# A graph network kernel: degrees in two parts, setup sums in half precision, keys of the next group made in the fourth round

## The diff under test

Six things are done. (1) The sums over windows use half-precision operands, `O16` and matrices that hold 0, 1 or -1; the zeroing matmuls are dropped, a total falls out of the same matmuls, and the second set of matmuls no longer reads the first's result. (2) Steps of the setup stand in another order: `EKEY` comes after the row gathers are asked for, constants before the gathers' end, the gate rows before the first group, the maximum over `XABS` after them; the loop bounds are loaded earlier. (3) VectorE makes a group's next keys after the first tile of the fourth round (it was after the second), and TensorE transposes them ahead of the fourth round (it was inside it). (4) The degree row is moved in two parts: that of 22 chunks once 69 sets of windows are copied, and that of 3 chunks at the end. (5) The two half-precision parts of the first operand are made from x with one scale per row, the upper part by ScalarE and the lower by VectorE. (6) The last stage has three output buffers.

```diff
-        ONEF = ...; TRI = pre(9825, WP, WP); STEP = ...; CORNER = ...     # F32
+        TRI, SAME, LATER, CORNER = (pre(9825 + 64 * i, 64, WP).bitcast(F16)[:, 0:WP] for i in range(4))
+        U3 = [*U2, RX]
+        FORE = START[NB - 1]                                              # 22 chunks
+        DEGR = [at(O_AG, FORE * P, F16, NC), at(28000, (NC - FORE) * P, F16, NC)]
...
 # setup, TensorE
-            pe.matmul(ps[4][0:WP, 0:WT + 1], ZZ[:, 0:WP], ZZ[:, 0:WT + 1], start=True, stop=False, skip_group_check=True)
             pe.wait_ge(S["cnt_ready"], 1)
-            for t in range(1, WT):
-                pe.matmul(ps[4][0:WP, t:WT], ONEF, CNT[:, 0:WT - t], start=False, stop=False, skip_group_check=True)
-            pe.matmul(ps[4][0:WP, 0:WT], TRI, CNT, start=False, stop=True, skip_group_check=True)
-            for t in range(WT):
-                i = pe.matmul(ps[4][0:WP, WT:WT + 1], ONEF, CNT[:, t:t + 1], start=False, stop=t == WT - 1,
+            pe.matmul(ps[4][0:WP, 0:WT + 1], TRI, CNTH[:, 0:WT + 1], start=True, stop=False, skip_group_check=True)
+            for t in range(1, WT + 1):
+                i = pe.matmul(ps[4][0:WP, t:WT + 1], O16[0:WP, 0:WP], CNTH[:, 0:WT + 1 - t], start=False, stop=t == WT,
                               skip_group_check=True)
...
 # setup, VectorE
-            dve.wait_ge(S["chunks_ready"], 1)
-            dve.scalar_tensor_tensor(EKEY[:, :, 1], ECH, -float(P), EDG[:, :, 1], ALU.mult, ALU.add)
-            dve.scalar_tensor_tensor(EKEY[:, :, 0], EDG[:, :, 0], float(NC), ECH, ALU.mult, ALU.add).then_inc(S["ekey_ready"], 1)
             dve.wait_ge(S["first_mm"], 1)
             dve.tensor_scalar(FIX, ps[5][0:WP, 0:WT], float(EC - 1), None, ALU.min).then_inc(S["rows_asked"], 1)
...
+            (EKEY, as above)
...
+            step(dve.tensor_scalar(CNTH[:, 0:WT], CNT, 1.0, None, ALU.max), "cnt_ready")
+            step(dve.tensor_tensor(VS[:, 1, :], FF, CNTH[:, 0:WT], ALU.add), "first_ready")
...
 # build
-                hot(g * GB + 3, 0, RB // 2)
+                hot(g * GB + 3, 0, 1)
                 keys_of(g + 1)
-                hot(g * GB + 3, RB // 2)
+                hot(g * GB + 3, 1)
                 turned_of(g + 1)
...
-                add_up(g * GB + 3, g + 1)
+                turn_keys(g + 1)
+                add_up(g * GB + 3)
...
 # degrees, SyncE and TensorE
+            sp.wait_ge(S["win_kept"], -(-FORE * P // (QW * W)))
+            sp.dma_start(DEGR[0], ATX[P:P + 1, :, 0:FORE * P]).then_inc(S["deg_in0"], 16)
             sp.wait_ge(S["win_kept"], NQ)
-            sp.dma_start(DEGR, counts[P:P + 1, 0:NC * N]).then_inc(S["deg_in"], 16)
+            sp.dma_start(DEGR[1], ATX[P:P + 1, :, FORE * P:N]).then_inc(S["deg_in1"], 16)
...
+            for h, (f, l) in enumerate(((0, FORE), (FORE, NC))):
+                pe.wait_ge(S[f"deg_in{h}"], 16)
+                for c in range(f, l):
+                    i = pe.matmul(ps[7 - h][0:P, c:c + 1], DEGR[h][:, (c - f) * P:(c - f + 1) * P], ones[0:NC, 0:1],
+                                  start=True, stop=True)
+                i.then_inc(S["deg_mm"], 1)
...
 # ScalarE: before the loop over windows
+            act.wait_ge(S["sums_done"], 1)
+            act.activation(sq, sq, ACT.Sqrt).then_inc(S["bounds_root"], 1)
 # ScalarE: degrees and upper parts
+            def upper(blocks):
+                for b in blocks:
+                    for c in range(START[b], START[b] + chunks_of(b)):
+                        i = act.activation(PA[0][:, c, :], XALL[:, c, :], ACT.Copy, scale=dsc[:, c:c + 1])
+                    i.then_inc(S["upper_done"], 1)
...
+            for h, cs in enumerate((slice(0, FORE), slice(FORE, NC))):
+                if h:
+                    upper(range(NB - 1))
+                act.wait_ge(S["deg_plus"], h + 1)
+                act.activation(sd[:, cs], sd[:, cs], ACT.Sqrt).then_inc(S["deg_root"], 1)
+                act.wait_ge(S["dsc_ready"], h + 1)
+            upper((NB - 1,))
 # VectorE: lower parts
+            def lower(b):
+                wait("upper_done", b + 1)
+                for c in range(START[b], START[b] + chunks_of(b)):
+                    i = dve.scalar_tensor_tensor(PA[1][:, c, :], XALL[:, c, :], dsc[:, c:c + 1], PA[0][:, c, :],
+                                                 ALU.mult, ALU.subtract)
+                i.then_inc(S["parts_done"], 1)
...
 # last stage
-                u, t = U2[b % 2][:, 0:m, :], T[:, 0:m, :]
-                if b >= 2:
-                    wait(f"out_stored{b % 2}", val(f"out_stored{b % 2}", s, b - 2))
+                u, t = U3[b % 3][:, 0:m, :], T[:, 0:m, :]
+                if b >= 3:
+                    wait(f"out_stored{b % 3}", val(f"out_stored{b % 3}", s, b - 3))
```

More of the change, by code:

```diff
@@ L115, in build @@
         small = {}
-        for name, cnt in (("dinv", NC), ("s1", NC), ("sd", NC), ("mv", 2 * CPB), ("rs", CPB), ("ab", 1),
+        for name, cnt in (("dinv", NC), ("s1", NC), ("sd", NC), ("dsc", NC), ("mv", 2 * CPB), ("rs", CPB), ("ab", 1),
                           ("gb", 6), ("st", 6 * CPB), ("sq", 3), ("mx", 3), ("sc", 3), ("si", 3), ("bd", 3), ("bc", 2)):
@@ L119, in build @@
             o += cnt * 4
-        dinv, s1, sd = (small[k][0:P] for k in ("dinv", "s1", "sd"))
+        dinv, s1, sd, dsc = (small[k][0:P] for k in ("dinv", "s1", "sd", "dsc"))
         mv = small["mv"][0:P].rearrange("p (c t) -> p c t", t=2)
@@ L192, in build @@
         CNT = pre(12124, WT, WP)
-        V3 = pre(12129, 2 * WT, WP).rearrange("p (k t) -> p k t", k=2)
+        VF, VS = (pre(12129 + 5 * i, WT, WP).bitcast(F16).rearrange("p (k t) -> p k t", k=2) for i in range(2))
+        CNTH = pre(12139, 3, WP).bitcast(F16)
         XABS = pre(12160, NC * D, P)
@@ L206, in build @@
         names = (
-            "edges_in pairs_in chunk_step chunks_ready nokey_ready ekey_ready ekey_stored wpack_in vectors_in x_in deg_in wc_kept rows_kept "
+            "edges_in pairs_in chunk_step chunks_ready nokey_ready ekey_ready ekey_stored wpack_in vectors_in x_in deg_in0 deg_in1 wc_kept rows_kept "
             "consts library iota_ready col_mm wc_mm wc_done rows_mm gate_pre gate_done rows_done setup_read "
@@ L214, in build @@
             "rows_in3 rows_in4 ends_known shift_mm cnt_ready cnt_mm first_ready delta_mm delta_ready "
-            "rounds_ready ends_ready "
+            "ends_mm rounds_ready ends_ready "
             "cmp_done tables_mm tables_read idx_ready gather_asked gather_in keys_made wk_ready ck_ready kr_mm kr_kept "
-            "hot_ready slots_done zeroed build_dve win_kept "
-            "deg_mm deg_plus deg_root "
+            "hot_ready slots_done zeroed win_kept "
+            "deg_mm deg_plus deg_root dsc_ready upper_done "
             "loops_set gated stage_w rx_in rx_free parts_done agg_done ag_ready dense_done dense_free xs_ready xt_ready u_ready "
@@ L225, in build @@
             "sd_ready var_ready r_ready z_ready pre_n n_ready nx_ready nx_copied x2_stored0 x2_stored1 "
-            "out_stored0 out_stored1 "
+            "out_stored0 out_stored1 out_stored2 "
         ).split()
@@ L263, in build @@
                     own += ["dense_free", "u_ready"]
-                if kind in ("prep", "gru_last"):
+                if kind == "gru_last":
                     own += ["u_ready"]
@@ L286, in build @@
                 if kind == "gcn2":
-                    event(f"out_stored{b % 2}", k, 16)
+                    event(f"out_stored{b % 3}", k, 16)
         def val(name, s, b=None):
@@ L382, in _ @@
                         sp.wait_ge(S["u_ready"], val("u_ready", s, b))
-                        sp.dma_start(ov[:, cs, :], U2[b % 2][:, 0:n, :]).then_inc(S[f"out_stored{b % 2}"], 16)
-            for i in ("out_stored0", "out_stored1"):
+                        sp.dma_start(ov[:, cs, :], U3[b % 3][:, 0:n, :]).then_inc(S[f"out_stored{b % 3}"], 16)
+            for i in ("out_stored0", "out_stored1", "out_stored2"):
                 sp.wait_ge(S[i], total[i])
@@ L518, in _ @@
                                   ALU.is_gt).then_inc(S["last_ready"], 1)
+            dve.wait_ge(S["chunks_ready"], 1)
+            dve.scalar_tensor_tensor(EKEY[:, :, 1], ECH, -float(P), EDG[:, :, 1], ALU.mult, ALU.add)
+            dve.scalar_tensor_tensor(EKEY[:, :, 0], EDG[:, :, 0], float(NC), ECH, ALU.mult, ALU.add).then_inc(S["ekey_ready"], 1)
             ioe = IOW[0:WP, 0:WP]
@@ L523, in _ @@
             dve.tensor_scalar(SHIFT, ioe, PCOL[0:WP], -1.0, ALU.subtract, ALU.is_equal)
-            step(dve.tensor_scalar(STEP, ioe, PCOL[0:WP], 1.0, ALU.subtract, ALU.is_equal))
+            step(dve.tensor_scalar(LATER, ioe, PCOL[0:WP], 1.0, ALU.subtract, ALU.is_equal))
             dve.wait_ge(S["consts"], CONST_ALL)
-            dve.tensor_tensor(STEP, ident[0:WP, 0:WP], STEP, ALU.subtract)
+            dve.tensor_scalar(LATER, LATER, -1.0, None, ALU.mult)
+            dve.tensor_scalar(SAME, ioe, PCOL[0:WP], None, ALU.is_equal)
```

(114 more changed lines are left out.)

14 lines of the change are left out of this document (1 added, 13 removed).

## The program it belongs to

```python
x = LN(x + gcn0(x))                  # deg^-1/2 norm, self-loops, PReLU
x = LN(x + sage2(relu(sage1(x))))    # mean over max(deg, 1)
x = LN(x + gru(x) ...)               # 4 layers: segment_sum(x @ W_l), GRU cell; + input
x = LN(x + gate * gcn2(leaky(gcn1(x))) + bias)
deg = segment_sum(ones, dst)         # GCN: + 1 for the self-loop
```

## The kernel as it stood

| | |
|---|---|
| median of 3 runs | 1079.39 us (1079.17 to 1080.14) |
| profiled execution | 1079.51 us |
| its span in the profile | 1077.7 us, mean granted clock 0.9 |
| PE, DVE, ACT, POOL busy | 940.5, 551.4, 304.3, 22.5 us |
| one-hot tiles (L644) | 136 of 1198 ns |
| window copies (L1162) and clears (L1168) | 78 of 1014 ns, 76 of 1007 ns |
| chain that ended last | PE 77%, DVE 10%, issue 4%, ACT 4%, DMA 3% |
| last copy of a window (L1181) | at 262.15 us, 0.32 us |
| degree transfer in the chain, 156 KB | 262.62 us, 7.60 us |
| last block's final multiplications (L735) | at 1072.69 us, 0.86 us |

### Profiler output for the unedited kernel

One profiled execution on the slowest core, in us unless ns is written; L12 is line 12 of the kernel. 1 busy time (PEld: TensorE's weight loads), 2 busy tenths in 40 slices (PEclk: granted clock), 3 DMA queues, 4 the chain that ended last, 5 costly groups with the idle time before them and its releaser, 6 DMA issues.

```text
span 1077.7 us, 14988 instructions
## 1 busy us (share of the span) xinstructions
PE 940.5 (87%) x5424; PEld 566.0 (53%) x5425; DVE 551.4 (51%) x1325; ACT 304.3 (28%) x415; POOL 22.5 (2%) x38
## 2 busy tenths in 40 slices
PE   5466665554899999999999999999999999899995
PEld 4356555443456556556545544554565455456453
DVE  8599998675557432256333332331333357544454
ACT  2114779996011111111022211211221234200000
POOL 2001000000000000000000000000000000000000
PEclk9665775555899999999999999999999999999998
DMA  5200000000000000001100000000000000000001
GB/s 134 73 6 5 10 5 5 5 5 6 15 20 25 16 1 1 8 20 27 29 1 1 1 16 1 1 1 15 1 1 21 14 15 20 12 1 1 17 20 31
DMA packets 21143, 16.26 MB, mean 15 GB/s; under 512 B 1400, under 2 KB 20277, under 8 KB 21093
## 3 DMA queue, kind: packets, MB, share of 16 engines
q1 hardware_dynamic: 20340, 14.09, 4.7%
q0 software_dynamic: 752, 1.47, 0.5%
HBM read 10.61 MB, written 4.79 MB: 14 GB/s over the span
## 4 chain that ended last, share of the span: by engine, by line
PE 77%; DVE 10%; issue 4%; ACT 4%; DMA 3%; POOL 0%; ACTq 0%; DVEq 0%; SPq 0%
PE windows L1036 52%; PE windows L994 7%; DVE arena L644 5%; PE windows L1059 4%; PE windows L1060 4%; PE windows L1067 2%; ACT counts L1162 2%; PE windows L1062 2%; PE windows L1061 2%; ACT windows L1168 1%; DMA out<-arena 1%; PE bank L1085 1%; PE windows L1070 1%; PE bank L1095 1%; DMA arena<-counts 1%
## 5 line engine op out<-in xcount | busy, mean ns | idle before, releaser
L1036 PE MATMUL windows<-counts,arena 125*128 125x500 f16 (+1 forms) x3150 | 610.7, 353 | 5.6 <-DVE arena L741 5.6
L1036 PEld LDWEIGHTS windows<-counts,arena 125*128 125x128 f16 x3150 | 305.8, 97 | 287.6 <-issue 8.4
L994 PE MATMUL windows<-arena 125*128 125x125 f16 x1088 | 116.7, 288 | 85.5 <-DVE arena L644 50.4
L644 DVE TENSOR_TENSOR arena<-arena 125x2000 f16<-125x2000 f16 x136 | 155.5, 1198 | 21.8 <-PE windows L994 19.3
L994 PEld LDWEIGHTS windows<-arena 125*128 125x128 f16 x1088 | 99.6, 132 | 101.6 <-DVE arena L644 83.8
L1162 ACT ACTIVATE counts<-windows 126x1000 f32 (+1 forms) x78 | 79.1, 1014 | 62.0 <-PE windows L994 62.0
L740 DVE TENSOR_SCALAR arena<-bank 125x512 f16<-125x512 f32 (+1 forms) x21 | 13.3, 634 | 156.1 <-PE bank L1085 156.1
L1212 ACT ACTIVATE arena<-windows 128x500 f32<-128x500 f32 (+1 forms) x42 | 22.6, 537 | 209.3 <-PE windows L1062 129.3
L1168 ACT ACTIVATE windows<-arena 128x1000 f32<-128x1000 f32 x76 | 76.5, 1007 | 2.4
L784 DVE TENSOR_TENSOR arena<-windows,arena 125x512 f32<-125x512 f32 (+1 forms) x14 | 8.9, 634 | 86.8 <-PE windows L1070 86.8
L1059 PE MATMUL windows<-arena 128*128 128x500 f32 (+1 forms) x112 | 51.4, 540 | 1.7 <-DVE arena L811 1.6
(11 more groups left out here) (252 smaller groups left out, 709.2 us busy)
## 6 DMA issues: line engine op xcount, KB each, us to landing
arena<-in_x SPq DMA_DIRECT2D x1, 1562.5 KB
arena<-in_x SPq DMA_DIRECT2D x4, 250.0 KB
x<-arena SPq DMA_DIRECT2D x4, 250.0 KB
arena<-x SPq DMA_DIRECT2D x4, 250.0 KB
out<-arena SPq DMA_DIRECT2D x4, 250.0 KB
counts<-in_edges SPq DMA_DIRECT2D x1, 781.2 KB
edge_keys<-counts SPq DMA_DIRECT2D x1, 781.2 KB
gate_weights<-counts SPq DMA_DIRECT2D x1, 768.0 KB, 8.0
```

The costliest lines, as they stand in the source:

```text
L644: dve.tensor_tensor(LM[:, r, :, 0:P, :], IO2.rearrange("p (a n) k -> p a n k", a=1).broadcast_to([P, SB, P, 2]), key.rearrange("p (j a k) ...
L994: pe.matmul(to[i], LM[:, r, i // 2, :, i % 2], LM[:, r, SB // 2 + i // 2, 0:WC, i % 2], start=False, stop=False, skip_group_check=True).th ...
L1036: i = pe.matmul(agg, part[:, k, :], AT[:, k, o_:o_ + m], start=k == 0 and q == 0, stop=k == NC - 1 and q == len(pin) - 1)
```

## Timing with the edit

Change in run time: -1.7%.

| | before | after |
|---|---|---|
| median | 1079.77 us (4 runs) | 1061.75 us (4 runs, 1060.91 to 1063.34) |
| ratio | | 0.9832, 95% interval 0.9814 to 0.9850 |
| span in the profile | 1077.7 us | 1059.1 us |
| VectorE's first step on the edges, start | 5.17 us | 5.55 us |
| first one-hot tile, start | 52.37 us | 46.47 us |

A one-hot tile is the matrix of zeros and ones that VectorE makes for one step of the build, and the first of them ends the setup. The table's starts divide the 18.6 us of span. The first tile comes 5.9 us earlier, although VectorE got its edges 0.4 us later. The build, from the first tile to the last copy, takes 208.8 us instead of 209.8. From the last copy to the first aggregation are 6.2 us instead of 14.1. The remaining 3.8 us come after that, of them 0.3 in the first 100 matmuls.

A forecast was written before the change was run, and what follows sets the result against it. The kernel was taken as serial in setup, adjacency build and degrees, with TensorE's aggregation setting the time elsewhere. Gains of 8 + 8.5 + 4 + 0.5 = 21 us led to 1058.4 us, range 1052 to 1065.

The forecast's parts named there:

- Degrees: Stretch from the last window to the first aggregation: start near 268 instead of 276.3 us, 8 us gained plus roughly 0.5.
- the ramp of the first aggregation: Beginning of the first aggregation: roughly 0.5 us more gained as ScalarE and VectorE share the parts TensorE waits for.
- The small transfer: Remaining piece of the degree row, about an eighth of the size: 2.5 us, hidden behind 22 of the 25 degree matmuls.
- ScalarE and VectorE share the scaling of x: Ahead of the first aggregation: both engines make the parts that TensorE waits for, roughly 0.5 us gained.
- Setup: Small steps handed between engines before the build: parts of 4.5, 2 and 2 us, estimated together at 8 us gained.
- The sums in half precision: Setup's window count sums, about 4.4 plus 2 us, to under 1 us; window comparison then exposed: gain about 4.5 us.
- asking for the row gathers before the key arithmetic: Setup: the key arithmetic, 1.2 us and its twin, no longer stands before the row gathers, 2 us gained.
- The reduction over x: Setup: the 3.5 us reduction runs beside the zeroing of PSUM windows, first key gather may end last: 2 us gained.
- An earlier start shifts the build bodily: Adjacency build: ScalarE is over 90% busy late, but an earlier start moves that whole chain by the same amount.
- Keys inside the fourth round: Build: moving the next group's keys within the fourth round of a group gains 0 to 1 us.
- Output: Last stage's end: VectorE no longer stands still for stores; TensorE could end near 1065.7, then 3.5 us element work; gain 4 us.
- The way to the other side: Build: later key store and earlier key requests cost about 3 us in each of 8 groups, 1083 us; slower given 0.02.

## Looking back

### Why the prediction was right, and where its terms were off

The forecast was 1058.4 us, 1052 to 1065 us, and the time is 1061.75 us: the direction and most of the mechanism held, two steps in the setup did not, and the gain was 18.0 us instead of 21. The main cause of the measured gain is that waits and work were taken out of three stretches in which the kernel is serial: in the profiles, whose span fell by 18.6 us, 8.2 us are gained around the degrees, 5.9 us in the setup and 3.5 us at the end, and the build was 1.0 us shorter. The largest part is the transfer of the degree row. It was issued after the last window's copy and TensorE stood 8.15 us for it. Now 22 of 25 chunks are moved while the build still runs. With only the wait of that transfer put back the kernel took 1069.59 us, 7.8 us more.

- **Degrees, forecast 8.5 us with the ramp of the first aggregation.** From the last window's copy to the first aggregation 14.1 us became 6.2 us, and the first 100 matmuls took 22.64 us instead of 22.93 us: 8.2 us together. The small transfer was estimated at 2.5 us; from issue to TensorE's next matmul it took 2.45 us. That ScalarE and VectorE share the scaling of x gave nothing to the start: from the end of the large set of degree matmuls to the first aggregation are 3.8 us now, and were 3.2 us.
- **Setup, forecast 8 us, measured 5.9 us.** This is the term that was mis-sized. Its parts were 4.5, 2 and 2 us, in truth 8.5 us, written as 8. The sums in half precision were put at 4.5 us (the 20 four-byte matmuls that the forecast counted are 10, with two records each; the 4.4 us they took were read rightly). With the count sums alone back in four bytes the first tile came 3.6 us later and the kernel took 1064.78 us, 3.0 us more. The stretch from the last row's comparison to the table of the first group, which also holds the second set of sums, shrank from 11.0 us to 5.8 us. But the 2 us from asking for the row gathers before the key arithmetic didn't exist. The question can't be put until TensorE's first 40 matmuls (4.43 us) are done, for which VectorE now idles 1.10 us, and VectorE has hardly a gap afterwards (0.26 us) until the last row is compared, where in the kernel before it waited 2.7 us for rows. That comparison ended 26.6 us after VectorE's first step on the edges, against 25.5 us before. With the key arithmetic back in front the first tile came 0.9 us earlier and the kernel took 1059.94 us. The step that failed was to read the key arithmetic, a 1.2 us row in the chain and its twin, as removable, without asking what VectorE would do in its place: put at a gain of 2 us, it was a loss of 0.9 us.
- **The reduction over x, forecast 2 us.** The 3.5 us instruction was expected to run beside the clearing of the PSUM windows, with the first gather of keys ending last. It does run beside it, but still last: TensorE waits 2.30 us for the keys, and VectorE starts them 0.02 us after the reduction, though the gather that they need, issued at 39.18 us, had landed after 2.9 us and the reduction ended at 44.47 us. So this step failed too. From the first group's table to its transposed keys 8.65 us became 7.7 us, a gain of 1.0 us. The loop bounds, loaded earlier, gave another 1.3 us between these keys and the first tile, which the forecast didn't name. Counted from VectorE's first step on the edges the setup so gained 5.1 + 1.0 + 1.3 - 1.1 = 6.3 us, and the edges came 0.4 us later. That the total is no further from 8 us is in part luck: the 1.3 us and a larger gain at the sums made up for part of what was missing.
- **An earlier start shifts the build bodily.** This held. The first tile came between 45.1 and 52.4 us in eight profiles, and the time from there to the last copy was 208.8 to 210.4 us in all of them, with no clear relation to the start. The 1.0 us by which the build was shorter in the changed kernel lies within this spread. ScalarE over 90% busy late in the build doesn't absorb it. Why not wasn't tested; that its backlog begins at a moment that the start sets is a guess.
- **Keys inside the fourth round, forecast 0 to 1 us.** With the old place the kernel took 1062.89 us, with a build of 210.4 us: 1.1 us more, which the scatter doesn't let one tell from nothing.
- **Output, forecast 4 us.** With two buffers put back the kernel took 1066.03 us, 4.3 us more. The three stores in the chain lasted 11.7 us; the forecast rightly took only what is left when TensorE's own three blocks are counted. It put 28.5 us for them and 3.5 us for the last block's element work. They took 28.7 us and 3.4 us.
- **The way to the other side** was that the late key store and the early request for keys make engines wait 3 us in each of 8 groups. The build's length shows no such wait.

With the transfer, the buffers, the count sums and the keys' place all undone the kernel took 1077.52 us, 15.8 us more, where the single prices give 15.1 us, or 13.6 to 14.2 us by the ratios to the kernel before. By the medians 7.8 us are the transfer, 4.3 us the buffers, 3.0 us the count sums and 2.5 us the other orders and sums of the setup, together 17.6 us of 18.0 us. Each figure is uncertain by some 0.7 us, as the changed kernel was timed beside a kernel before of 1079.77 us and the others beside 1080.42 and 1080.02 us.

### What to carry to other kernels

Where a kernel is serial, the duration of a removed wait is its worth, and such gains add up, here to within 1 to 2 us. A transfer that a late result seems to force can often be split, so that all but the last small piece leaves early. A row in the chain is only worth removing if the engine has something ready to do in its place: look at the wait behind it and at how full the engine is up to the next hand-over, for here two instructions moved off the chain just uncovered a wait for another engine and came back later. Of several stores in the chain of a stage, only the excess over the other engine's own work is gained.

### What the runs showed of the hardware

- **A row read out of one partition moved at some 27 KB per us.** The transfer of 156.25 KB (25 x 3125 x 2 bytes) from one partition's row to 25 partitions took 7.6 us in the chain, that of 18.75 KB (25 x 375 x 2 bytes) 2.45 us. The difference is 137.5 KB in 5.15 us, some 27 KB per us beyond a fixed part of under 2 us, and the 137.5 KB of the early part moved within 5.0 us (236.3 to 241.3 us), at the same rate. A store of 250.0 KB from 125 partitions, by the profile's count, took 4.12 us in the chain with two output buffers. The Trainium skill, in "DMA: Bandwidth & Descriptors", section "Anatomy of one DMA — SWDGE (gpsimd) path", puts a transfer of GpSimd's queue at about 2.0 us and its bytes over 436 GB/s; for SyncE's small transfer here, an estimate of 2.0 us by these figures, that comes near. For the large one they would give an estimate of 2.4 us, and there the measured 7.6 us decides.
- **A higher clock ahead of a pause of TensorE left the sum unchanged.** Windows of the changed kernel, then of the one with two output buffers (stretch, length, busy time and count of each engine, granted clock, DMA):

```profile
255.20:257.70 2.50, 2.48 (x23) 2.39 (x22) 0.12 (x1) 0.32 (x1) 0.00 (x0) 0.50 0.05 8
261.50:264.20 2.70, 2.70 (x7) 0.98 (x8) 2.64 (x11) 2.70 (x11) 0.00 (x0) 0.50 0.01 3
264.30:267.00 2.70, 2.70 (x14) 1.25 (x13) 2.63 (x13) 1.22 (x5) 0.00 (x0) 1.00 0.00 0
```

```profile
256.00:257.40 1.40, 1.40 (x23) 1.32 (x22) 0.12 (x1) 0.32 (x1) 0.00 (x0) 1.00 0.00 0
261.20:264.90 3.70, 3.68 (x9) 1.32 (x10) 3.64 (x14) 3.70 (x14) 0.00 (x0) 0.50 0.01 2
266.00:268.00 2.00, 2.00 (x10) 0.87 (x9) 1.30 (x9) 1.19 (x4) 0.00 (x0) 0.99 0.00 0
```

  The same 22 degree matmuls ran at a granted clock of 0.50 (1.2 GHz) in 2.50 us and at 1.00 (2.4 GHz) in 1.43 us. After the pause for the roots both kernels were at 0.50, the second for longer, so that from the last window's copy to the end of the first 100 aggregation matmuls 28.84 us and 28.79 us passed. A gain of 1 us ahead of a pause of TensorE was given back behind it, in this pair of profiles. The Trainium skill, in "TensorE: Matmul & The Clock Gate", section "What's actually happening", has the clock follow TensorE's recent activity between two levels; these rows agree, with 0.50 in the stretch after the pause and 1.00 behind it.
- **Small four-byte matmuls cost over three times as much as half-precision ones.** Ten records of a 125 x 1 product in four bytes, two to a matmul, took 2.24 us, 0.45 us a matmul; five of 125 x 5 in half precision took 0.67 us, 0.13 us each, both at a granted clock of 0.50 (1.2 GHz).
